# FFN preparation: token normalisation shared by ScalarE and VectorE, sigmoids and last logits reordered

## The edit

ScalarE normalises the first two tiles of each group and VectorE the last two; TensorE's transposes wait for both. ScalarE's program is written out in another order: the sigmoids of groups 0 and 1 stand ahead of the copies of the last transposed group, and each further sigmoid stands behind the copy of its own logits. TensorE makes the last group's logits ahead of the first gate and up matmuls. The same code serves both FFN phases.

```diff
+def ln_subtract(dve, x, xn, moments, g, normed):
+    for t in range(4 * g + 2, 4 * g + 4):
+        last = dve.tensor_scalar(xn[:, t, :], x[:, t, :], moments[:, t, 0:1], moments[:, t, 4:5],
+                                 ALU.subtract, ALU.mult)
+    last.then_inc(normed, 1)
 def ln_scale(act, x, xn, moments, g, scaled, normed):
     act.wait_ge(scaled, g + 1)
-    for t in range(4 * g, 4 * g + 4):
+    for t in range(4 * g, 4 * g + 2):
         last = act.activation(xn[:, t, :], x[:, t, :], ACT.Identity, scale=..., bias=...)
...
+            def affinity(c):
+                act_e.wait_ge(logits_out, c + 1)
+                act_e.activation(aff[:, 4 * c:4 * c + 4, :], lg[:, 4 * c:4 * c + 4, :], ACT.Sigmoid).then_inc(
+                    affinity_ready, 1)
             for c in range(NC):
                 ln_root(act_e, moments, varied, rooted, c)
                 ln_scale(act_e, x, xn, moments, c, scaled, normed)
-                if c >= 1:
+                if 1 <= c < 3:
                     transposed(c - 1)
-                if c >= 2:
-                    logits_copied(c - 2)
-            transposed(NC - 1)
-            logits_copied(NC - 2)
-            logits_copied(NC - 1)
-            for c in range(NC):
-                act_e.wait_ge(logits_out, c + 1)
-                act_e.activation(aff[...], lg[...], ACT.Sigmoid).then_inc(affinity_ready, 1)
+            logits_copied(0)
+            transposed(2)
+            logits_copied(1)
+            affinity(0)
+            affinity(1)
+            transposed(3)
+            logits_copied(2)
+            affinity(2)
+            logits_copied(3)
+            affinity(3)
...
                 if g >= 1:
                     ln_finish(dve, link, moments, g - 1, rooted, scaled)
+                    ln_subtract(dve, x, xn, moments, g - 1, normed_too)
             ln_finish(dve, link, moments, NT // 4 - 1, rooted, scaled)
+            ln_subtract(dve, x, xn, moments, NT // 4 - 1, normed_too)
...
                 pe.wait_ge(normed, c + 1)
+                pe.wait_ge(normed_too, c + 1)
...
+            logits(NC - 1)
             pe.wait_ge(split_done, 2)
-            pe.wait_ge(xT_split, 1)
-            up_step(0, 0, 0, 0)
-            logits(NC - 1)
-            for c in range(1, NC):
+            for c in range(NC):
                 pe.wait_ge(xT_split, c + 1)
                 up_step(0, c, c, c)
```

More of the change, by code:

```diff
@@ L120, in ffn_phase @@
         scaled = sem("scaled")
-        normed = sem("normed")
+        normed, normed_too = sem("normed"), sem("normed_too")
         arrived = [sem(f"arrived{c}") for c in range(NC)]
@@ L303, in _ @@
                 ln_scale(act_e, x, xn, moments, c, scaled, normed)
-                if c >= 1:
+                if 1 <= c < 3:
                     transposed(c - 1)
-                if c >= 2:
-                    logits_copied(c - 2)
-            transposed(NC - 1)
-            logits_copied(NC - 2)
-            logits_copied(NC - 1)
-            for c in range(NC):
-                act_e.wait_ge(logits_out, c + 1)
-                act_e.activation(aff[:, 4 * c:4 * c + 4, :], lg[:, 4 * c:4 * c + 4, :], ACT.Sigmoid).then_inc(
-                    affinity_ready, 1)
+            logits_copied(0)
[8 more added lines that the diff above has]
+            affinity(3)
             def weights_out(c):
```

## What the kernel has to compute

```python
x = x + 0.5 * ffn(layernorm(x))
x = x + attention(layernorm(x))
x = x + 0.5 * ffn(layernorm(x))

def ffn(h):                                   # 64 experts of width 64, top 8
    logits = h @ router_w                     # [tokens, 64]
    affinity = sigmoid(logits)
    top_scores, top_idx = top_k(affinity, 8)
    top_w = top_scores / (sum(top_scores) + 1e-9)
    shared = (silu(h @ sgate) * (h @ sup)) @ sdown
    for each expert e:
        act = silu(h @ gate[e]) * (h @ up[e])
        routed += (act * mask[:, e]) @ down[e]
    return shared + routed
```

## Where the time went without the edit

| what | value |
|---|---|
| median of the runs | 1257.12 us |
| profiled execution, own time | 1254.13 us |
| profiled execution, span | 1252.1 us |
| PE busy | 1121.9 us (90%) |
| DVE busy | 1025.3 us (82%) |
| ACT busy | 700.7 us (56%) |
| POOL busy | 528.7 us (42%) |
| 12.00 to 23.00 us | PE 8.97, DVE 5.87, ACT 7.88, POOL 6.30 us busy |
| 23.00 to 35.00 us | PE 6.36, DVE 8.03, ACT 5.79, POOL 5.67 us busy, no DMA |

### One profiled run, no edit

One profiled execution on the slowest core, in us unless ns is written; L12 is line 12 of the kernel. 1 busy time (PEld: TensorE's weight loads), 2 busy tenths in 40 slices (PEclk: granted clock), 3 DMA queues, 4 the chain that ended last, 5 costly groups with the idle time before them and its releaser, 6 DMA issues. The chain is left out here.

```text
span 1252.1 us, 26884 instructions
## 1 busy us (share of the span) xinstructions
PE 1121.9 (90%) x8663; PEld 905.8 (72%) x8663; DVE 1025.3 (82%) x2048; ACT 700.7 (56%) x1749; POOL 528.7 (42%) x914
## 2 busy tenths in 40 slices
PE   4899999999765879899899998989867999999998
PEld 4788888888543558677777786878655788888886
DVE  5699999999558797887888989874235799999998
ACT  5555555555573555655565665565656555555554
POOL 3233233332003475655667767477534232333231
PEclk9899999999865679999999999999986999999999
DMA  2466777675122110111111111011000677777674
GB/s 54 95 144 143 154 153 149 140 154 114 44 76 83 35 42 14 37 42 43 43 35 42 43 42 43 9 43 42 8 12 7 137 154 150 142 151 156 147 141 100
DMA packets 91897, 105.30 MB, mean 84 GB/s; under 512 B 58080, under 2 KB 75680, under 8 KB 83872
## 3 DMA queue, kind: packets, MB, share of 16 engines
q1 hardware_dynamic: 90752, 103.61, 37.1%
q10 hardware_dynamic: 1056, 0.52, 0.2%
HBM read 99.49 MB, written 4.60 MB: 83 GB/s over the span
## 5 line engine op out<-in xcount | busy, mean ns | idle before, releaser
L332 ACT ACTIVATE silu_f<-bank 128x512 f32<-128x512 f32 x264 | 158.1, 600 | 247.1 <-PE bank L500 247.0
L498 PE MATMUL bank<-xhi_f,whi_f 128*128 128x512 f32 x528 | 211.4, 400 | 12.7 <-ACT silu_f L332 7.3
L231 POOL CAST whi_f<-raw_f 128x256 fp32r<-128x256 f32 (+1 forms) x132 | 61.8, 468 | 377.6 <-issue 264.1
L500 PE MATMUL bank<-xhi_f,wlo_f 128*128 128x512 f32 x528 | 210.9, 399 | 0.0
L499 PE MATMUL bank<-xlo_f,whi_f 128*128 128x512 f32 x528 | 209.6, 397 | 0.0
L439 DVE TENSOR_TENSOR alo_f<-act_f,ahi_f 128x512 fp32r<-128x512 f32 x264 | 203.2, 770 | 0.4
L434 DVE TENSOR_TENSOR act_f<-gated_f,mask_f 128x512 f32<-128x512 f32 x256 | 187.2, 731 | 17.6 <-DVE gated_f L422 5.9
L422 DVE TENSOR_TENSOR gated_f<-silu_f,bank 128x512 f32<-128x512 f32 x256 | 173.5, 678 | 12.8 <-PE bank L500 12.2
L341 ACT ACTIVATE ahi_f<-act_f 128x512 fp32r<-128x512 f32 x264 | 165.1, 625 | 9.2 <-DVE act_f L419 5.1
L1032 DVE TENSOR_SCALAR hot<-idxb,keyno 128x1024 f16<-128x1024 f16 x256 | 148.6, 624 | 0.0
L1164 PE MATMUL bank<-ctab,hot 128*128 128x128 f16 x2048 | 127.4, 221 | 9.4 <-DVE G L1074 6.4
(11 more groups left out here) (200 smaller groups left out, 2023.9 us busy)
## 6 DMA issues: line engine op xcount, KB each, us to landing
mask_f<-mask_dram_f SPq DMA_DIRECT2D x124, 512.0 KB, 6.0
idxb<-idx_dram SPq DMA_DIRECT2D x60, 256.0 KB, 3.7
raw_f<-n_ffn_expert_gate_k_dram SPq DMA_DIRECT2D x64, 64.0 KB, 5.9
raw_f<-in_ffn_expert_up_k_dram SPq DMA_DIRECT2D x64, 64.0 KB, 5.6
raw_f<-n_ffn_expert_down_k_dram SPq DMA_DIRECT2D x64, 64.0 KB, 5.2
muq_dram<-qsp SPq DMA_DIRECT2D x4, 512.0 KB, 3.5
muq<-muq_dram SPq DMA_DIRECT2D x16, 128.0 KB, 2.2
cwin<-cpad SPq DMA_DIRECT2D x80, 16.0 KB, 1.8
```

Of the source, the lines that this page charges most:

```text
L332: act_e.activation(silu[m % 2][:, :], gate_ps[m % 2][:, :], ACT.Silu).then_inc(silu_done, 1)
L498: pe.matmul(out, whi[slot][:, i, :], hi, start=first, stop=False)
L500: return pe.matmul(out, wlo[slot][:, i, :], hi, start=False, stop=last)
```

## A guess before measuring

No engine was taken as full: a chain of dependent steps up to VectorE's first product sets the pace. Two FFNs at 3.7 us gave 1257.1 - 7.4 = 1249.7 us, predicted as 1250, 8 in 10 between 1244 and 1255 us.

## Measured

Faster: a run takes 0.96% less time than it did.

The kernel after took 1243.59 us (median of six runs, 1240.33 to 1245.81) beside 1253.42 us for the kernel before in all its six runs; the ratio is 0.9904, 95% interval 0.9886 to 0.9923, so some 12.0 us less. The two medians lie 9.8 us apart. The six runs of the kernel before fall into four of 1252 to 1254 us and two of 1257 and 1258 us; the 1257.12 us of its first three runs is one of the higher two. The profiled execution has a span of 1240.9 us where the one of before had 1252.1 us, 11.2 us less.

What follows compares the result with a forecast made beforehand.

Steps and rivals of the forecast that it cites:

- The term of the first product: In each FFN's preparation, VectorE's first product starts 3.7 us sooner, near 30.5 us in the first; 7.4 us in all.
- Everything behind shifts: Behind the first product, all work merely moves earlier, as masks and loads start from this chain too; no further gain counted.
- The strongest way to be slower: VectorE's subtractions and GpSimd's remainders block each other, table load delays last transposed group; last logits 2 us later, 1261 us.

## Review

### Why the prediction missed the size

Forecast was 1250 us (1244 to 1255), by a first product 3.7 us earlier in each of the two FFN phases, 7.4 us in all, with everything behind it merely shifted. Measured was 1243.59 us, just under the range, and 12.0 us less than before by the ratio 0.9904 (0.9886 to 0.9923): right in its direction, too small in its size. The sum also started from 1257.1 us, the median of three runs, where six runs give 1253.42 us; from there 7.4 us less would have been 1246.0 us.

**Main cause of the outcome.** Two things add up. In each FFN's preparation VectorE reaches its first product earlier, by 3.43 and 3.75 us: by 2.6 and 2.9 us because the last logits reach it earlier, and by 0.8 us each because the sigmoids and their products are done when it comes to the sums. That is 7.2 us. And TensorE's clock no longer falls to its 1.2 GHz level right behind that product, which makes the stretch from the product to the restart of the expert loop 10.57 and 10.56 us long instead of 12.97 and 13.06 us; that is 4.9 us. The granted clock from 34 to 39 us was 0.50 before; from 31 to 34 us in the kernel after it was 1.00. The two parts make 12.1 us in the profiled executions, whose spans differ by 11.2 us, as stretches elsewhere were 0.9 us longer.

**The term of the first product: right in sum by luck, as two errors cancel.** Forecast 7.4 us, measured 7.2 us. The forecast put the last choice near 23.9 us, and it came at 25.09 us; 0.3 us of that is the tokens' later arrival. No run tested where the rest comes from. In the first FFN two of VectorE's 128x4 steps on the way to the last logits took 1.25 and 1.02 us beside GpSimd's remainders instead of 0.17 us each, but the kernel before had two such steps too, of 1.02 and 0.75 us. And the copies of the last transposed group, which the forecast put at 21.4 us with a table load and two sigmoids ahead of them, ended only at 22.55 us. From the last choice to the first product the forecast took 6.5 to 6.8 us, and it was 31.10 - 25.09 = 6.01 us: where VectorE before had idled 0.69 us for GpSimd's first product with the sigmoids, it now went from the choice to the sums without a wait.

**"Everything behind shifts": this step failed.** The forecast took the stretch behind the first product as fixed. Before, TensorE had idled 3.66 us for the first silu, worked 0.9 us and idled 1.97 us more, and then ran nine gate and up matmuls 0.43 us apart instead of 0.23 us, (0.43 - 0.23) x 9 = 1.8 us, and turned the weights in 2.50 instead of 1.91 us. That makes 2.4 us for each FFN. The forecast read the row of the idle engine only as slack. The Trainium skill, "TensorE: Matmul & The Clock Gate", Part 1 (The HAM clock gate), says that a hardware block gates TensorE's clock between half and full rate by how busy the engine has been of late; the rows agree, with 0.50 behind 5.6 us of idle time in two pieces and 1.00 behind 1.98 us. How long TensorE idled doesn't settle it alone, as the last section shows.

**The clock as the cause was tested both ways.** With only 28 useless matmuls put into the idle stretch of the kernel before, and nothing of the change, the kernel took 1251.28 us, ratio 0.9972 (0.9954 to 0.9990); in its second FFN the product stood where it had been, 29.69 us behind VectorE's first statistics (29.76 us before), and the restart of the loop followed after 10.57 us instead of 13.06. In its first FFN the clock fell all the same, and the restart took 12.17 us. With the whole change but three of TensorE's matmuls made to wait for the product, the kernel took 1248.18 us; in its first FFN the clock fell behind 2.45 us of idle time and the restart took 12.85 us, in its second the clock stayed up and it took 11.27 us.

**Which part of the change did what.** The forecast took 0.8 us a group off ScalarE for the split, stepped the new order through with it, and gave neither a share of the 3.7 us. With the split alone (VectorE takes two of four tiles, all orders as before; 1250.14 us) the first product came 3.1 and 3.0 us sooner, nearly all that the whole change does there, but TensorE still idled 3.69 us, the clock was down behind it, and the restart took 12.29 and 12.68 us. With the order alone (all four tiles on ScalarE, ScalarE's and TensorE's new order; 1248.25 us) the product came 1.4 us sooner in each FFN, the clock stayed up, and the restart took 10.57 and 10.58 us. With TensorE's part of the order alone (1250.26 us) the product came 2.2 and 2.6 us sooner, and the clock stayed up in one FFN. So the parts don't add up: on top of the split, the order gives 0.3 and 0.75 us at the product and 1.7 and 2.1 us by the clock.

**ScalarE's part of the order is the doubtful one.** It puts the table load and two sigmoids, 2.0 us, ahead of the copies that the last logits need. In the whole change TensorE waits 1.34 us for these copies, and the last choice comes 20.10 and 19.99 us behind the statistics, not sooner than with the split alone, 19.61 and 19.94 us. In return the sums no longer wait for the sigmoids: from the last choice to the product it takes 6.01 us, where it takes 6.84 us with the split alone. No run had the split with TensorE's part of the order alone, so whether ScalarE's part gains or loses in the whole change stays open.

**The strongest way to be slower** was that VectorE and GpSimd hold each other up and the last logits come later. The first half happened, as VectorE's 128x4 step of 1.25 us beside GpSimd shows, but ScalarE's copy of the last logits started at 24.68 us instead of 26.98 us all the same, 2.3 us earlier.

### What to carry to other kernels

When a change shortens the time for which TensorE waits, price the matmuls behind the wait as well: look at the granted clock of the stretch that follows, and at the distance between its matmuls, before calling that stretch a mere shift. An idle stretch of an engine that isn't the bottleneck can still cost, as 2.4 us here. And test the parts of a change one at a time: here the split moved the chain but left the clock down, the order kept the clock up but moved the chain less, and only the two together gave 12 us.

### What the runs showed of the hardware that was not expected

The length of the idle time alone doesn't decide whether the clock falls. Seven kernels were profiled, the two of this change and five variants, with two FFN phases each. In the whole change with three matmuls held back, it fell behind 2.45 us in the first FFN and stayed at 1.00 behind 3.32 us in the second. In the kernel before with 28 extra matmuls, it fell with 0.23 + 2.08 us in the first FFN and stayed up with 0.26 + 2.03 us in the second. In all four phases with 3.7 us and a further 1.3 to 2 us of idle time it was down behind the product. Of the ten phases with less idle time it was down in three, all of them in a first FFN. What else decides was not found, and each kernel was profiled once.

VectorE's small steps stretch beside GpSimd. Timeline of the kernel after, VectorE first, then GpSimd:

```profile
12.35 1.25 DVE L32 TENSOR_SCALAR moments_f<-moments_f 128x4 f32<-128x4 f32 x1
...
13.79 0.60 DVE L64 TENSOR_SCALAR xn_f<-xs,moments_f 128x128 f32<-128x128 f32 x2
...
16.10 1.02 DVE L58 SCALAR_TENSOR_TENSOR moments_f<-moments_f 128x4 f32<-128x4 f32 x1
...
17.04 1.29 DVE L64 TENSOR_SCALAR xn_f<-xs,moments_f 128x128 f32<-128x128 f32 x2
```

```profile
12.30 1.26 POOL L256 TENSOR_TENSOR xlo_f<-xnT_f,xhi_f 128x512 fp32r<-128x512 f32 x1 [1.52 <-ACT xhi_f L302]
...
15.83 1.26 POOL L256 TENSOR_TENSOR xlo_f<-xnT_f,xhi_f 128x512 fp32r<-128x512 f32 x1 [2.26 <-ACT xhi_f L302]
17.04 0.40 POOL L239 CAST whi_f<-raw_f 128x256 fp32r<-128x256 f32 x1
17.52 0.73 POOL L243 TENSOR_TENSOR wlo_f<-raw_f,whi_f 128x256 fp32r<-128x256 f32 x1
```

The 128x4 step at 12.35 us ends only as GpSimd's subtraction of 12.30 us does, near 13.6 us, and took 1.25 us; at 6.31 us, with GpSimd idle, the same step took 0.17 us. The one at 16.10 us ends with GpSimd's at 17.1 us. Two tiles normalised on VectorE took 0.60 us at 13.79 us, with GpSimd idle by then, and 1.29 us at 17.04 us, beside GpSimd's cast and subtraction. No run took GpSimd's work away to test what couples the two. The Trainium skill, "Trainium Architecture — The Big Picture", section "What this means for kernel authors", says that VectorE and GpSimd share a pair of SBUF ports under an exclusive lock, not a split of bandwidth; the 1.25 us step that ends with GpSimd's agrees with it.
